# A mirrored step's backward sums between the two halves' cosines, a mask by halves around the first tail, and another schedule of row loads and row sums

## What was changed

TensorE: in a mirrored step with a mirrored step two before it, the backward sums of step n-2 stand between the cosines of half 0 and the turn of half 1. VectorE: the mask of the turned words, one operation of 1024 columns, becomes two of 512; the second stands behind the first tail of the next step, and in mirrored steps the turn of the adjacency and the reduction of row sums stand ahead of the first tail rather than behind the second. Schedule: the loads of rows in the blocks off the diagonal move from positions 8, 16, 24, 32 to 5 (8 in a first block), 15, 21, 28; one load of the first diagonal block moves from 16 to 23; the row sums are spread otherwise, and ScalarE counts half a chunk in 6 places rather than 7.

```diff
@@ -119,9 +119,12 @@
                                  (11, 2, w1, "S"), (13, 2, w1 + 1, "S"), (15, 3, 0, "F"), (17, 3, 1, "F"), (21, 3, 2, "F"), (25, 3, 3, "F")])
             BACKS[base + 9] = (k, w1)
             BACKS[base + 17] = (k + 2, w1)
-            for of in range(4):
-                plan_loads(k + 3 + of, range(base + 8 + 8 * of, base + 12 + 8 * of))
-                plan_sums(k + of, [], range(base + 8 * of, base + 8 + 8 * of))
+            late = 3 if f == 0 else 0
+            for of, pos in enumerate((5 + late, 15, 21, 28)):
+                plan_loads(k + 3 + of, range(base + pos, base + pos + 4))
+            plan_sums(k, range(base, base + 8) if f == 0 else (), range(base if f == 0 else base - 4, base + 4))
+            for of in range(1, 4):
+                plan_sums(k + of, [], range(base - 4 + 8 * of, base + 4 + 8 * of))
         else:
             ORDER += [(2 * g, g), (2 * g + 1, g)]
             plan_turns(base, k, [(-1, 0, 0, "F"), (1, 0, 1, "F"), (3, 0, 2, "M"), (5, 0, 3, "M"), (7, 1, 0, "F"), (9, 1, 1, "F"),
@@ -129,9 +132,14 @@
             if g == 0:
                 plan_loads(2, [1, 2, 3, 4])
             plan_loads(k + 3, [base + 12, base + 13, base + 14, base + 15])
-            plan_loads(k + 4, [base + 16, base + 17, base + 18, base + 19])
-            plan_sums(k, range(base - 8, base) if g else (), range(base + (8 if g else 4), base + 12))
-            plan_sums(k + 1, range(base + 8, base + 16), range(base + 12, base + 16))
+            if g == 0:
+                plan_loads(k + 4, [base + 23, base + 24, base + 25, base + 26])
+                plan_sums(k, (), range(base + 4, base + 12))
+                plan_sums(k + 1, (), [*range(base + 12, base + 16), base + 16, base + 18, base + 20, base + 22])
+            else:
+                plan_loads(k + 4, [base + 16, base + 17, base + 18, base + 19])
+                plan_sums(k, range(base - 8, base), range(base - 4, base))
+                plan_sums(k + 1, (), range(base + 8, base + 16))
     TURNS.sort()
     TURN_AT = {pos: i for i, (pos, _, _, _) in enumerate(TURNS)}
 
@@ -273,7 +281,6 @@
         AT_PLACE = [19, 20, 12, 13, 14, 15, 16]
         at_words = [kb4(i).bitcast(u32) for i in AT_PLACE]
         at8 = [kb4(i).bitcast(fp8).rearrange("p (i b) -> p i b", b=B) for i in AT_PLACE]
-        mirror_masks = [kb4(12 + 2 * j, 2).bitcast(fp8).rearrange("p (v i b) -> p v i b", v=2, b=B) for j in range(2)]
         ones_all = kb4(12)[:, 0:P]
         hsum = counts[:, 0:2 * P]
         rowsums = kb4(16)[:, 2 * P:4 * P]
@@ -999,20 +1006,21 @@
                                                in1=at8[F_OF[n] % 2][:, :, UNITS[n][1] % B],
                                                op0=ALU.add, op1=ALU.mult).then_inc(tail_done, 2)
 
-            def back_mask(n):
+            def back_mask(n, half):
                 m = MIRROR[n]
                 j = PAIR_OF[n]
                 s = UNITS[n][1]
-                dve.wait_ge(turned_done, 2 * m + 2)
-                if (j, 0) in M_READY:
-                    dve.wait_ge(at_ready, M_READY[(j, 1)] + 1)
+                dve.wait_ge(turned_done, 2 * m + half + 1)
+                if (j, half) in M_READY:
+                    dve.wait_ge(at_ready, M_READY[(j, half)] + 1)
                 else:
                     dve.wait_ge(at_back[j % 2], 16 * (2 * BACK_COUNT[j]))
-                if m >= 2:
+                if m >= 2 and half == 0:
                     dve.wait_ge(back_summed, m - 1)
-                mask = mirror_masks[j % 2][:, :, P * (s % PT):P * (s % PT + 1), :].rearrange("p v i b -> p v b i")
-                nc.vector.tensor_tensor(back_words[m % 2].rearrange("p (v b i) -> p v b i", v=2, b=B),
-                                        turned.rearrange("p v (b i) -> p v b i", b=B), mask, ALU.mult).then_inc(back_masked, 2)
+                of = slice(HALF * half, HALF * (half + 1))
+                mask = at8[2 + 2 * (j % 2) + half][:, P * (s % PT):P * (s % PT + 1), :].rearrange("p i b -> p b i")
+                nc.vector.tensor_tensor(back_words[m % 2][:, of].rearrange("p (b i) -> p b i", b=B),
+                                        turned[:, half, :].rearrange("p (b i) -> p b i", b=B), mask, ALU.mult).then_inc(back_masked, 1)
 
             def add_back(n):
                 m, s = MIRROR[n], UNITS[n][1]
@@ -1052,7 +1060,7 @@
                         add_acc(run)
                         adds[0] += 3
                 if mirrored(n - 1):
-                    back_mask(n - 1)
+                    back_mask(n - 1, 0)
                 if n - 1 in QUARTERS:
                     panel, quarter = QUARTERS[n - 1]
                     t0 = PT * panel + 4 * quarter
@@ -1060,17 +1068,24 @@
                     nc.vector.tensor_tensor(uT_lo[:, P * t0:P * (t0 + 4)], back_ps[:, :], uT_hi[:, P * t0:P * (t0 + 4)],
                                             ALU.subtract).then_inc(uT_copied, 1)
                 if mirrored(n):
+                    if n in TURN_AT:
+                        turn(TURN_AT[n])
+                    if n - 2 in SUMS_H:
+                        sum_halves(*SUMS_H[n - 2])
                     tail(n, 0)
                 elif n < END:
                     own_mask(n)
+                if mirrored(n - 1):
+                    back_mask(n - 1, 1)
                 if mirrored(n - 2):
                     add_back(n - 2).then_inc(back_added, 1)
                 if mirrored(n):
                     tail(n, 1)
-                if n - 2 in SUMS_H:
-                    sum_halves(*SUMS_H[n - 2])
-                if n in TURN_AT:
-                    turn(TURN_AT[n])
+                if not mirrored(n):
+                    if n - 2 in SUMS_H:
+                        sum_halves(*SUMS_H[n - 2])
+                    if n in TURN_AT:
+                        turn(TURN_AT[n])
                 if n in MERGES:
                     merge_counts(MERGES[n])
                 for panel, e in LATE.items():
@@ -1182,7 +1197,8 @@
 
             seen = set()
 
-            def cosines(n):
+            def cosines(n, between):
+
                 panel, s = UNITS[n]
                 own = slice(P * s, P * (s + 1))
                 for p in (panel, s // PT):
@@ -1218,6 +1234,8 @@
                         nc.tensor.matmul(to[:, half, :], uT_hi[:, own], uT_hi[:, at], start=True, stop=False, skip_group_check=True)
                         nc.tensor.matmul(to[:, half, :], uT_hi[:, own], uT_lo[:, at], start=False, stop=False, skip_group_check=True)
                         nc.tensor.matmul(to[:, half, :], uT_lo[:, own], uT_hi[:, at], start=False, stop=True, skip_group_check=True).then_inc(cos_done, 1)
+                    if half == 0 and between:
+                        between(n - 2)
 
             known = set()
 
@@ -1273,8 +1291,8 @@
 
             for n in range(STEPS):
                 if n < END:
-                    cosines(n)
-                if mirrored(n - 2):
+                    cosines(n, back_sums if mirrored(n) and mirrored(n - 2) else None)
+                if mirrored(n - 2) and not mirrored(n):
                     back_sums(n - 2)
                 for m in SUMS_AT.get(n, ()):
                     own_sums(m)
```

## The program it belongs to

```python
h = jnp.maximum(_layernorm(x), 0.0)
deg = jnp.clip(adj.sum(axis=1), 1.0)
dis = deg ** (-0.5)
adj_norm = dis[:, None] * adj * dis[None, :]
diffusion = adj_norm @ h - h
norms = jnp.maximum(jnp.linalg.norm(h, axis=-1), 1e-8)
sim = h @ h.T / (norms[:, None] * norms[None, :])
attn = jax.nn.softmax(beta * sim * adj, axis=1)
out = x + diffusion + jax.nn.sigmoid(alpha) * (attn @ h - h)
```

## Baseline

| | |
|---|---|
| median of 3 runs | 1852.22 us (1851.18 to 1856.08) |
| profiled execution, its own time | 1851.46 us |
| its span in the trace | 1849.5 us |
| TensorE busy (matmul) | 1764.4 us, 95% |
| VectorE busy | 1198.9 us, 65% |
| ScalarE busy | 977.4 us, 53% |
| GpSimd busy | 1136.6 us, 61% |
| mean granted TensorE clock | 0.987 |

### Its profile

The page is one execution under the profiler, slowest core; times in us unless marked ns, Lnnn a source line. Parts: engine busy times, 40 slices in busy tenths (PEclk is TensorE's granted clock), DMA queues, the critical chain, the costliest instruction groups (busy, mean ns, idle before and its releaser), DMA issues. The chain is left out here.

```text
span 1849.5 us, 48115 instructions
## 1 busy us (share of the span) xinstructions
PE 1764.4 (95%) x20042; PEld 1494.1 (81%) x20042; DVE 1198.9 (65%) x1774; ACT 977.4 (53%) x1513; POOL 1136.6 (61%) x1110
## 2 busy tenths in 40 slices
PE   6789999999999999999999999999999999999999
PEld 4567887778887888778887888788778888888888
DVE  5568877778888887778888878787669611011111
ACT  6667678876666678866665666568773000000000
POOL 8788898777888788777877888778660300000000
PEclk9899999999999999999999999999999999999999
DMA  9994777794987777795977788896347454445520
GB/s 138 159 144 109 127 104 97 98 149 111 132 105 127 126 104 92 105 139 113 131 100 116 127 114 118 139 124 70 115 161 273 171 176 179 175 167 202 186 103 12
DMA packets 177946, 242.18 MB, mean 131 GB/s; under 512 B 24004, under 2 KB 147140, under 8 KB 173636
## 3 DMA queue, kind: packets, MB, share of 16 engines
q0 software_dynamic: 141440, 67.12, 45.6%
q1 hardware_dynamic: 30148, 158.87, 23.1%
q10 hardware_dynamic: 6144, 13.11, 2.5%
HBM read 364.90 MB, written 75.50 MB: 238 GB/s over the span
## 5 line engine op out<-in xcount | busy, mean ns | idle before, releaser
L567 POOL TENSOR_TENSOR arena<-arena 128x1024 f32<-128x1024 f32 x224 | 530.5, 2368 | 185.5 <-DVE arena L987 185.1
L725 ACT ACTIVATE banks<-banks,consts 128x512 f32<-128x512 f32 (+1 forms) x512 | 406.8, 795 | 344.3 <-PE banks L1216 303.5
L987 DVE SCALAR_TENSOR_TENSOR arena<-banks,consts,arena 128x512 f16<-128x512 f32 x448 | 358.5, 800 | 110.8 <-ACT arena L739 110.3
L1247 PE MATMUL banks<-h,arena 128*128 128x129 f16 x2304 | 407.7, 221 | 11.6 <-POOL arena L573 9.8
L1249 PE MATMUL banks<-hlo,arena 128*128 128x128 f16 x2304 | 407.0, 220 | 0.0
L1250 PE MATMUL banks<-h,arena 128*128 128x129 f16 x2304 | 406.9, 221 | 0.0
L739 ACT ACTIVATE arena<-banks,consts 128x512 f16<-128x512 f32 x448 | 379.1, 846 | 16.4 <-POOL arena L567 1.6
L1014 DVE TENSOR_TENSOR arena<-banks,arena 128x1024 f32<-128x1024 f32 x224 | 271.0, 1210 | 103.7 <-issue 98.1
L1268 PE MATMUL banks<-h,arena 128*128 128x129 f16 x1792 | 318.2, 222 | 5.0 <-issue 2.7
L1270 PE MATMUL banks<-h,arena 128*128 128x129 f16 x1792 | 318.1, 219 | 0.0
L1269 PE MATMUL banks<-hlo,arena 128*128 128x128 f16 x1792 | 318.0, 218 | 0.0
(11 more groups left out here) (148 smaller groups left out, 2744.3 us busy)
## 6 DMA issues: line engine op xcount, KB each, us to landing
at_scratch<-arena SPq DMA_DIRECT2D x128, 512.0 KB, 6.1
arena<-at_scratch SPq DMA_DIRECT2D x32, 2048.0 KB, 9.0
arena<-adj_in_dram POOLq DMA_DIRECT2D x120, 512.0 KB, 14.0
arena<-at_scratch SPq DMA_DIRECT2D x24, 512.0 KB, 8.7
arena<-adj_in_dram POOLq DMA_DIRECT2D x16, 256.0 KB, 19.3
h_scratch<-asb SPq DMA_DIRECT2D x8, 512.0 KB, 8.4
arena<-h_scratch SPq DMA_DIRECT2D x8, 512.0 KB, 5.8
arena<-h_scratch ACTq DMA_DIRECT2D x8, 512.0 KB, 3.5
```

The costliest lines, as they stand in the source:

```text
L567: nc.gpsimd.tensor_tensor(own_words[n % 3], words[n % 2], at8[F_OF[n] % 2][:, :, UNITS[n][1] % B], ALU.mult).then_inc(own_masked, 1)
L725: nc.scalar.activation(cos_at[SLOT[n]][:, of, :], cos_at[SLOT[n]][:, of, :], ACT.Exp, bias=ebias[:, 0:1], scale=ab[:, 1:2]).then_inc(exp_d ...
L987: nc.vector.scalar_tensor_tensor(out=w[:, :, 0], in0=cos_at[SLOT[n]][:, half, :], scalar=cneg, in1=w[:, :, 1], op0=ALU.add, op1=ALU.subtra ...
L1247: nc.tensor.matmul(acc_ps[:, bank, col:col + P + 1], head[:, of], h1[:, s, 0:P + 1], start=(first and t % 3 == 0), stop=False, skip_group_ ...
```

## Measured

Slower: a run takes 0.6% more time than it did.

| | before | after |
|---|---|---|
| median | 1851.56 us (6 runs, 1848.84 to 1856.08) | 1862.81 us (6 runs, 1860.37 to 1864.87) |
| profiled execution, its own time | 1851.46 us | 1861.21 us |
| span in the trace | 1849.5 us | 1859.3 us |
| VectorE, matmul busy | 1198.9, 1764.4 us | 1195.2, 1767.8 us |
| mean granted TensorE clock | 0.987 | 0.986 |

The change makes the kernel slower: ratio 1.006, 95% interval 1.0044 to 1.0077. The spans in the two traces differ by 9.8 us, the medians by 11.3.

The account below looks back on a forecast made before the run. The prediction took TensorE to bound the kernel where the change acts. Late loads 7.2 + 3 us and slack 4 us, less 2 us for a later load, made 12 us: 1852 - 12 = 1840 us, between 1826 and 1856.

Parts of the forecast that it names:

- TensorE bounds the mirrored step: Middle of a mirrored block: TensorE is busy 25.00 of 25 us, so moving backward sums can't shorten such a stretch.
- three late loads of rows: Places where tails stand behind a turn awaiting rows: 7.2 us should go in two, another 3 us in a third.
- the sum of 12 us: Whole kernel: 7.2 + 3 + 4 - 2 = 12 us saved, from 1852 to 1840 us.
- way to the other side: Turn and reduction ahead of the first tail lose 0.25 us in about 90 steps: 22 us, ending at 1862; slower, 0.15.
- The forecast gave 2 us for it: First diagonal block: a load issued seven steps later was set against the gains as a cost of 2 us.
- the slack in each half's chain: Tail waits decided by slack within a step: more room for the second half's chain saves 4 us, a sixth of 27.

## Review

### Why the prediction was wrong

The forecast was 1840 us, 12 us faster; the kernel took 1862.81 us, 11.3 us slower, outside of the range of 1826 to 1856. The main cause is VectorE's turn of the adjacency and row-sum reduction, which the change moved ahead of the first tail of a mirrored step: with these two put back behind the second tail, and all else of the change kept, the kernel took 1843.31 us, 19.5 us less. The medians add up like this:

| kernel | us | step |
|---|---|---|
| before | 1851.6 | |
| new schedule of loads and row sums alone | 1828.7 | -22.9 |
| and the mask by halves | 1836.6 | +7.9 |
| and the backward sums between the halves | 1843.3 | +6.7 |
| and turn and reduction ahead of the first tail: the change | 1862.8 | +19.5 |

The kernel before, timed again beside these kernels, had medians from 1851.2 to 1853.0 us, so by an estimate from these a step of this table is good to some 2 us. The steps also depend on what they are taken on: with the loads and row sums of before, the whole new order took 1906.32 us, 54.8 us more than before, and with the new ones it costs 34.1.

Point by point:

- That TensorE bounds the mirrored step, and so the moved backward sums can't shorten it: right. A mirrored step takes 4.89 us before and 4.90 after.
- That three late loads of rows would be mended for about 10 us: right, and a little low. The three places cost 14.2 us beyond the ordinary step before and nothing after. It put this down to a block's third load, three positions earlier; the rows that came late there are those of the fourth, which moves four positions, from 32 to 28 (the last of them was issued at 993.35 us in the kernel before and landed at 1010.65, where VectorE's wait ahead of step 208 ended). The new schedule brought 8.7 us more than that in all, most of it at a place that the forecast did not read: ahead of step 24, where ScalarE's row count had waited 5.2 us for rows. Alone it makes the kernel 1.2% faster (ratio 0.9877, 0.9861 to 0.9894).
- The step that failed: in the sum of 12 us the moved turn stood at nothing, and it was priced only by its length, as a way to the other side, 0.25 us in each of some 90 steps. It has also a wait in it, for rows that a DMA brings. VectorE takes its work in program order, so what stands first in a step must be ready first. Moved from behind the second tail to ahead of the first, the turn of step 95 was reached 0.57 us after the step's first exponential instead of 4.40, its loads being issued at the same positions. Those rows had landed 4.0 us after that exponential, 0.4 us ahead of the turn; now they land 4.3 us after it, and the turn waited 3.76 us for them, and both tails with it. The Trainium skill says the same of the order ("PSUM — Partial Sum Buffer", section "Engine vs sequencer instructions": the queues of ScalarE, VectorE and GpSimd are strict FIFO); the trace agrees, with both tails held behind the turn that waited 3.76 us. This happened in the steps 95 and 183 (10.0 us together) and for 0.9 us in step 39; with only these three turns put one step later the kernel took 1852.21 us, 10.6 less. The longest wait, of 5.3 us, is that of the chunk whose load the first diagonal block issues seven steps later. The forecast gave 2 us for it; it cost 5.9, and with the turns behind the second tail VectorE waited for no rows there or anywhere else.
- The way to the other side (turn and reduction pile up ahead of the first tail and TensorE waits for it) was given as 1862 us. The time ended there, but by another mechanism: that this figure was met is luck. The piling up of VectorE work did not occur: steps with a turn take 4.90 us in the changed kernel. It does occur when turn and reduction are moved ahead in the old order, with the whole mask ahead of them as well: then 74 such steps take 5.55 us, and the kernel 1913.21 us, 62 us more than before, with only 3 us more of waits for rows (the turn of step 95 waited 0.3 us there: in that slower kernel its last rows landed 2.0 us after the step's first exponential, and not 4.0). With the mask by halves beside the move they take 4.89 or 4.90 us, with the backward sums between the halves or behind them; so it is the mask by halves that keeps the piling off, and it is of use only together with the move. The two together do not pay: the fastest kernel here has the new schedule alone, 1828.66 us.
- That the slack in each half's chain would bring 4 us: wrong in sign. Mask by halves and backward sums between the halves cost 14.6 us, and for the mask by halves the forecast had no term at all. The mask's part is largely shown: in a diagonal step behind a mirrored one its second half stands behind that step's own word, and TensorE, which needs the bank, waits for it 7.1 us in 7 places; with the turns behind the second tail and this half put ahead of the step's own word the kernel took 1836.66 us, 6.6 less than with the turns behind alone. With the backward sums behind both halves this wait is 6.5 us in 7 places, so it belongs to the 7.9 us of the mask. Two masks of 677 ns instead of one of 1210 are 0.14 us more of VectorE in each mirrored step, which TensorE hides in the middle of a block. (The Trainium skill, "VectorE: DVE Perf Modes", section "The TRN2 errata — SBUF-src ops pay a fixed extra latency per instruction", has (N + 151)/0.96 ns for an f32 add of two tensors, 691 ns at 512 elements; an estimate by it for 1024 is 1224 ns. The operation here is a multiplication with one operand in PSUM, and the trace is within 2% of both.)

What stays open: why the backward sums between the halves cost 5.5 to 6.7 us. Their effect on the waits for rows, as expected, was not seen, and their cost is spread over the entries of blocks and the first mirrored run, which no run here took apart (the steps 83 and 171 take 4.89 us with the mask by halves alone and 5.31 once the backward sums stand between the halves). Nor is it settled why step 82 takes 6.36 us with the mask by halves alone and 4.81 without. Of the 19.5 us for the turns ahead some 2 lie outside of the waits named here.

### What to carry to other kernels

When an operation is moved up in the order of an in-order engine, list what it waits for, not only how long it takes: a wait that was hidden behind other work is now in front of it. Here the rows had landed 0.4 us ahead of their reader, and the move was 3.8 us long. Both could be read ahead of time in the trace of the kernel before, from the issue of the load, its time to landing and the start of the reader. A change that bundles a schedule with an order should be timed in parts: here the one was worth 23 us, and the other cost 34. Parts need not add up either: on the old schedule the same order cost 55.

### What the runs showed of the hardware

A wait of TensorE of 3 to 4 us in the midst of full work brings a spell at 1.2 GHz in some cases, and not in all: with 3.3 us idle ahead of step 96 the mean granted clock of that 25 us window was 0.93, while the kernel before lost 3.5 us at step 208 with the clock at 1.00:

```profile
1000.00:1025.00 25.00, 21.53 (x268) 18.32 (x266) 18.86 (x26) 12.21 (x17) 16.01 (x14) 1.00 0.57 113
```

Nearly the same idle time of TensorE so cost 3.7 us in the one case (step 208 of before, after 4.5 us of waiting by VectorE) and 5.1 us in the other (the steps 96 to 98 of after, after 3.8 us).
